# Attention with experts on one core: the chunk loop over three chunks, the output's inverse square root on Pool

**Trace summary.** How to read it: one execution, slowest core, us unless ns; L and a number is a source line. 1 busy time by engine, 2 the same in 40 slices (tenths; PEclk the granted TensorE clock), 3 DMA queues, 4 the chain that set the end, 5 groups by cost and what they waited for, 6 DMA issues and landing times.

```text
span 278.6 us, 4572 instructions
## 1 busy us (share of the span) xinstructions
PE 217.2 (78%) x1586; PEld 159.0 (57%) x1586; DVE 140.7 (51%) x431; ACT 75.9 (27%) x182; POOL 130.7 (47%) x156
## 2 busy tenths in 40 slices
PE   7599748885979797939987875989499879789700
PEld 2477625654566566539875762767456757467500
DVE  1932897999983828364413130323221433324696
ACT  2041203110101010113313141725521844512610
POOL 2043051276752475641774755365557534440471
PEclk9899977999798989888999998699979999999965
DMA  6959999000000020591179753032223202618912
GB/s 180 399 209 381 426 441 391 4 2 0 1 2 1 0 59 0 166 397 42 41 261 407 272 198 104 20 95 88 86 77 103 87 32 72 216 66 279 322 58 94
DMA packets 15702, 42.35 MB, mean 152 GB/s; under 512 B 2485, under 2 KB 10938, under 8 KB 14016
## 3 DMA queue, kind: packets, MB, share of 16 engines
q1 hardware_dynamic: 11792, 32.64, 31.3%
q0 software_dynamic: 3456, 8.92, 9.9%
q10 hardware_dynamic: 432, 0.50, 0.8%
HBM read 34.71 MB, written 7.86 MB: 153 GB/s over the span
## 4 chain that ended last, share of the span: by engine, by line
PE 44%; DVE 28%; another core or an unknown queue 11%; issue 6%; ACT 6%; POOL 2%; DMA 2%; ACTq 1%; DVEq 0%; POOLq 0%
PE bank L1320 8%; DVE x_sb L1100 4%; PE bank L1494 4%; PE bank L1184 4%; DVE w_mem L923 4%; PE bank L1333 3%; PE bank L1346 3%; PE bank L1199 2%; DVE w_mem L767 2%; DVE w_mem L771 2%; PE bank L1337 2%; PE bank L1300 2%; PE bank L1288 2%; PE bank L1261 2%
## 5 line engine op out<-in xcount | busy, mean ns | idle before, releaser
L1320 PE MATMUL bank<-xb_mem,w_mem 128*128 128x128 f32 x384 | 52.4, 289 | 8.7 <-issue 5.7
L676 POOL DMA_INDIRECT y_rows<-y_mem,codes x36 | 36.3, 1008 | 40.9 <-DVE y_mem L977 29.6
L1320 PEld LDWEIGHTS bank<-xb_mem,w_mem 128*128 128x128 f32 x384 | 48.7, 203 | 11.7 <-issue 11.6
L969 DVE TENSOR_TENSOR h_mem<-h_mem,bank 128x128 f32<-128x128 f32 x32 | 9.2, 288 | 63.3 <-ACT h_mem L527 34.9
L668 POOL DMA_INDIRECT xg_mem<-xn_rows,codes x36 | 35.3, 980 | 10.4 <-issue 10.1
L645 POOL TENSOR_SCALAR w_mem<-w_mem,cst 128x256 f32<-128x256 f32 x16 | 15.0, 946 | 42.7 <-ACT w_mem L500 32.9
L923 DVE TENSOR_TENSOR w_mem<-bank,w_mem 128x512 f32<-128x512 f32 x32 | 20.5, 683 | 12.1 <-PE bank L1199 12.1
L977 DVE COPY y_mem<-bank 128x256 f32<-128x256 f32 x36 | 13.9, 421 | 17.8 <-remote 10.4
L1199 PE MATMUL bank<-w_mem 32*128 32x256 f32 x128 | 18.1, 399 | 2.7 <-DVE w_mem L923 2.7
L1333 PE MATMUL bank<-w_mem,h_mem 128*128 128x256 f32 x64 | 17.4, 396 | 2.9 <-DVE y_mem L977 2.9
L1184 PE MATMUL bank<-w_mem 128*128 128x512 f32 x32 | 19.6, 745 | 0.0
(11 more groups left out here) (150 smaller groups left out, 348.4 us busy)
## 6 DMA issues: line engine op xcount, KB each, us to landing
w_mem<-w_exp_dram SPq DMA_DIRECT2D x3, 3456.0 KB, 22.0
w_mem<-w_exp_dram SPq DMA_DIRECT2D x7, 1152.0 KB, 7.5
w_mem<-y_rows SPq DMA_DIRECT2D x8, 512.0 KB, 7.9
x_sb<-x_dram SPq DMA_DIRECT2D x4, 256.0 KB, 5.6
w_mem<-w_qkvg_dram SPq DMA_DIRECT2D x2, 512.0 KB, 7.6
w_mem<-decay_dram SPq DMA_DIRECT2D x1, 1024.0 KB, 9.7
xn_rows<-w_mem SPq DMA_DIRECT2D x2, 512.0 KB, 3.1
xnt_rows<-w_mem SPq DMA_DIRECT2D x1, 1024.0 KB, 5.1
```

The lines of the kernel that those rows point to most:

```text
L676: nc.gpsimd.indirect_dma_start(y_rows, bass.IndirectOffsetOnAxis(ap=codes[:, c, 1:2], axis=0), ysb[:, k % YRING, :], None, bounds_check=RO ...
L1320: last = nc.tensor.matmul(ps_gu[j][:, m * P:(m + 1) * P], w[:, o:o + P], xbT[:, p % 2, (2 * g + j) * P:(2 * g + j + 1) * P], start=(g == 0 ...
```

**Timings so far.**

- median of three runs: 285.65 us (280.8 to 288.33)
- the profiled execution: its time, its span: 280.8 us, 278.6 us
- TensorE busy (granted clock over the span): 217.2 us, 78% (0.912)
- VectorE busy: 140.7 us, 51%
- Pool busy: 130.7 us, 47%
- ScalarE busy: 75.9 us, 27%
- chain that ended last, by engine: PE 44%, DVE 28%, another core or an unknown queue 11%, issue 6%, ACT 6%, POOL 2%

**Reference program.**

```python
xn = layernorm(x)                            # x: 2 x 512 tokens of 256 features
x = x + attention(xn) + experts(xn)

def attention(x):                            # 16 heads of 16
    q, k, v = heads(x @ wq.T), heads(x @ wk.T), heads(x @ wv.T)
    scores = (q @ k.T) * HD ** -0.5 * gamma[head] ** (i - j) * (i >= j)
    y = layernorm(scores @ v) * ln_w + ln_b
    return (y * silu(x @ wg.T)) @ wo.T

def experts(x):                              # 32 experts, top 4, inner size 192
    rw = softmax(top4(x @ router.T + b)) * 1.8
    routed = sum(rw[e] * (silu(x @ gate[e].T) * (x @ up[e].T)) @ down[e].T for e in top4)
    return routed + shared_expert(x)
```

**Patch.** The loop is put in a new order over three chunks: in turn t, chunk t has its scores and its values weighed, chunk t-1 its output normalised and gated, chunk t-2 its output projected and added. Scores of a chunk go to four banks at once. The transposed output is first copied to SBUF by ScalarE; VectorE takes its moments; Pool makes the inverse square root by a power and one Newton step (before: a shift and three Newton steps on VectorE); ScalarE applies scale and shift. Banks are dealt out anew: routing products go to the bank of the queries and keys, the keys' transposes and the gated output's transposes to that of the projected output. The last two chunks end in expert steps 0 to 2, and the first expert unit leaves the loop. The SyncE queue also waits for the last key transposes ahead of the tenth pair of weights.

```diff
-        ps_s = [ps_s0, ps_s1]
-        ps_xt, ps_gu, ps_dn, ps_og, ps_ot = [ps_qk, ps_vg], [ps_sg, ps_s0], [ps_s1, ps_y], ps_tr, ps_po
+        ps_s = [ps_s0, ps_s1, ps_sg, ps_tr]
+        ps_xt, ps_gu, ps_dn, ps_og, ps_ot = [ps_qk, ps_vg], [ps_s0, ps_s1], [ps_sg, ps_tr], ps_y, ps_po
...
+            sp.wait_ge(kt_ps, states_before(NT))
# ScalarE
+            def take_output_tokens(t):
+                act.wait_ge(yt_ps, t + 1)
+                nc.scalar.copy(ytok[:, t % 2, :], ps_y[:, D:2 * D]).then_inc(ytok_sb, 1)
+            def normalise_output(t):
+                act.wait_ge(nm_sb, t + 1)
+                if t >= 2:
+                    act.wait_ge(z_sb, t - 1)
+                nc.scalar.activation(yn[:, t % 2, :], ytok[:, t % 2, :], ACT.Identity, scale=yrstd[:, t % 2:t % 2 + 1],
+                                     bias=shift_y[:, t % 2:t % 2 + 1]).then_inc(yn_sb, 1)
...
             def expert_step(s):
-                if s + 1 < PAIRS:
+                if 0 < s < PAIRS - 1:
                     take_pair_tokens(s + 1)
...
-                if 0 < s < PAIRS:
+                if s < PAIRS:
                     gate_unit(2 * s)
+                if s == 0:
+                    take_output_tokens(NT - 1)
+                    take_transposed(NT - 2)
...
                     gate_unit(2 * s + 1)
+                if s == 0:
+                    normalise_output(NT - 1)
...
             for t in range(NT):
+                if t >= 1:
+                    take_output_tokens(t - 1)
                 if t + 1 < NT:
-                    take_projections(t + 1)
-                if t == NT - 1:
+                    take_queries_keys(t + 1)
+                else:
                     take_pair_tokens(0)
+                if t >= 2:
+                    take_transposed(t - 2)
+                if t + 1 < NT:
+                    take_values_gate(t + 1)
+                else:
+                    take_pair_tokens(1)
                 if t >= 1:
-                    take_transposed(t - 1)
-                if t == NT - 1:
-                    gate_unit(0)
+                    normalise_output(t - 1)
+                take_outputs(t)
...
# Pool
+            def output_scale(t):
+                s = slice(t % 2, t % 2 + 1)
+                pool.wait_ge(mo_sb, t + 1)
+                step(nc.gpsimd.tensor_tensor(yrstd[:, s], yvar[:, :], minus_half[:, :], ALU.pow))
+                step(nc.gpsimd.tensor_scalar(ynewton[:, :], yrstd[:, s], yrstd[:, s], yhalf[:, :], ALU.mult, ALU.mult))
+                step(nc.gpsimd.tensor_scalar(yrstd[:, s], ynewton[:, :], 1.5, yrstd[:, s], ALU.add, ALU.mult))
+                nc.gpsimd.tensor_scalar(shift_y[:, s], yrstd[:, s], ymv[:, 0:1], -1.0, ALU.mult, ALU.mult
+                                        ).then_inc(nm_sb, 1)
...
             mask_queries(0)
+            spread_values(0)
             for t in range(NT):
-                spread_values(t)
                 if t + 1 < NT:
                     mask_queries(t + 1)
+                if t >= 1:
+                    output_scale(t - 1)
+                if t + 1 < NT:
+                    spread_values(t + 1)
                 if t >= 1:
                     gate_output(t - 1)
...
+            output_scale(NT - 1)
             gate_output(NT - 1)
# VectorE
-            def normalise_output(t, between=()):
-                dve.wait_ge(yt_ps, t + 1)
-                step(nc.vector.bn_stats(ystats[:, :], ps_y[:, D:2 * D]))
+            def output_moments(t):
+                dve.wait_ge(ytok_sb, t + 1)
+                step(nc.vector.bn_stats(ystats[:, :], ytok[:, t % 2, :]))
                 step(nc.vector.bn_aggr(ymv[:, :], ystats[:, :]))
-                inverse_sqrt(yrstd[:, :], ymv[:, 1:2], var[:, 0:1], newton[:, 0:1], half_v[:, 0:1], between)
-                if t >= 2:
-                    dve.wait_ge(z_sb, t - 1)
-                nc.vector.tensor_scalar(yn[:, t % 2, :], ps_y[:, D:2 * D], ymv[:, 0:1], yrstd[:, :],
-                                        ALU.subtract, ALU.mult).then_inc(yn_sb, 1)
+                nc.vector.tensor_scalar(yvar[:, :], ymv[:, 1:2], EPS, None, ALU.add)
+                nc.vector.tensor_scalar(yhalf[:, :], ymv[:, 1:2], EPS, -0.5, ALU.add, ALU.mult).then_inc(mo_sb, 1)
...
             for t in range(NT):
+                for r in range(HG // 2):
+                    decay_scores(t, r)
+                if t == 0:
+                    take_logits()
+                if t % CPB > 0:
+                    update_state(t - 1)
+                if t >= 1:
+                    output_moments(t - 1)
...
+                if t >= 2:
+                    add_residual(t - 2)
                 if t % CPB < CPB - 1:
                     decay_keys(t)
...
# TensorE
             def route(t):
-                if t >= 1:
-                    pe.wait_ge(yn_sb, t)
+                pe.wait_ge(qk_sb, t + 2)
...
             def expert_step(s):
...
+                if s == 0:
+                    transpose_outputs(NT - 1)
+                    transpose_back(NT - 2)
...
             for t in range(NT):
                 more = t + 1 < NT
-                scores(t, 0)
+                scores(t)
+                if t % CPB > 0:
+                    chunk_products(t - 1)
                 if t >= 1:
                     transpose_outputs(t - 1)
+                if 1 <= t < NT - 1:
+                    project_qk(t + 1)
+                if not more:
+                    transpose_pair(0)
+                if t >= 2:
+                    transpose_back(t - 2)
+                if more:
+                    project_vg(t + 1)
+                    route(t)
+                else:
+                    transpose_pair(1)
+                if t >= 2:
+                    project_out(t - 2)
+                from_state(t)
+                weigh_values(t)
                 if t % CPB < CPB - 1:
                     transpose_keys(t)
...
```

More of the change, by code:

```diff
@@ L239, in build @@
         ystats = early(6)
+        yhalf = early(1)
+        ynewton = early(1)
+        yvar = early(1)
+        minus_half = early(1)
         ymv = early(2)
-        yrstd = early(1)
+        yrstd = early(2)
+        shift_y = early(2)
+        ytok = early(2, D)
         yn = early(2, D)
@@ L308, in build @@
         yt_ps = sem("yt_ps")
+        ytok_sb = sem("ytok_sb")
+        mo_sb = sem("mo_sb")
+        nm_sb = sem("nm_sb")
         vg_ps = sem("vg_ps")
@@ L496, in take_features, with take_queries_keys, take_values_gate @@
                                ps_s[u % 2][:, :].rearrange("p (g n) -> p g n", g=KT)).then_inc(xnT_sb, 1)
-            def take_projections(t):
+            def take_queries_keys(t):
                 act.wait_ge(qk_ps, t + 1)
                 nc.scalar.copy(qk[:, t % 2, :], ps_qk[:, :]).then_inc(qk_sb, 1)
+            def take_values_gate(t):
                 act.wait_ge(vg_ps, t + 1)
                 nc.scalar.copy(v[:, t % 2, :], ps_vg[:, 0:D]).then_inc(vg_sb, 1)
+                if t >= 3:
+                    act.wait_ge(z_sb, t - 2)
                 nc.scalar.activation(gate[:, t % 3, :], ps_vg[:, D:2 * D], ACT.Silu).then_inc(vg_sb, 1)
@@ L577, in _ @@
             take_features(0)
-            take_projections(0)
+            take_queries_keys(0)
+            take_values_gate(0)
             for u in range(1, NT // 2):
@@ L1013, in _ @@
             for t in range(NT):
-                decay_scores(t, 0)
-                decay_scores(t, 1)
+                for r in range(HG // 2):
[6 more added lines that the diff above has]
+                    output_moments(t - 1)
+                if t == T_RANK:
+                    take_ranks()
+                    assign_slots()
+                if t == T_RANK + 1:
+                    weigh_choices()
+                    one_hot_positions()
+                if t == T_RANK + 2:
+                    one_hot_blocks()
+                if t == T_INVERT:
+                    take_inverse()
+                    make_codes()
+                if t == T_EXPERT:
+                    take_block_experts()
+                if t >= 2:
+                    add_residual(t - 2)
                 if t % CPB < CPB - 1:
@@ L1018, in _, with finish_attention @@
                 if t == 0:
-                    take_logits()
-                if t >= 1:
[L1021 to L1030, removed]
-                    choose_experts()
[L1032 to L1048, removed]
+                    choose_experts()
+            def finish_attention(s):
+                if s == 0:
+                    output_moments(NT - 1)
+                    add_residual(NT - 2)
+                if s == 2:
+                    add_residual(NT - 1)
             for s in range(PAIRS + 1):
-                expert_step(s, (lambda: add_residual(NT - 1)) if s == 2 else None)
+                expert_step(s, lambda: finish_attention(s))
             def later(q):
@@ L1154, in route_ranks @@
                 for t in range(NT):
```

(84 more changed lines are left out.)

32 lines of the change are left out of this document (13 added, 19 removed).

**Forecast.** The loop was taken as bound by TensorE and VectorE waiting on each other, afterwards by TensorE. Gains of 14 us (chunks 1 to 6) and 3 us (chunk 7), less 2.5 us, gave about 14.5 us: 271 us, range 262 to 279 us.

**Effect.** The median of twelve runs fell from 285.17 us (280.06 to 288.33) to 277.51 us (272.35 to 279.64). The interval reaches to 0.9804, so these runs alone do not quite settle a gain of over 2%. In a later session the same kernel took 270.53 us (268.72 to 277.02) beside 283.3 us (280.98 to 285.95), a ratio of 0.9584 (0.9513 to 0.9655), which does. The profiled run took 272.35 us beside 280.8 us before.

What follows compares the result with a forecast made beforehand.

Steps and rivals of the forecast that it cites:

- the normalisation that the forecast was about: VectorE's 0.54 us normalisation of chunk t-1's output, which TensorE's routing and state products of chunk t had to await.
- the forecast's circle: Attention loop: TensorE's products wait for VectorE's normalisation through one shared PSUM bank; about 15 us of waits, none hidden.
- the forecast's 11 us: Predicted time per chunk, perhaps 11 us, once the loop is bound by TensorE; chunk 5 took 13.40 us before.
- where the forecast had 14: Predicted gain over chunks 1 to 6 of the loop: 2.3 us from each, 14 us.
- Nothing TensorE needs within a chunk is then made in the same chunk except the four decayed scores: Claim for the new loop: only the decayed scores are made in the same chunk, and projections hide them.
- TensorE's 10.4 us takes over: Routing chunks: VectorE, 12.02 us busy of 12.50 us, falls to about 9 us, so TensorE's 10.4 us binds.
- 3 us from chunk 7: Predicted gain in the loop's chunk 7, where 14.10 us held 9.85 us of TensorE work.
- The forecast's 14.10 us: Length the prediction took for chunk 7 before the change, holding 9.85 us of TensorE work.
- the give-back of 2.5 us behind the loop: Last chunk's normalisation lies behind two expert units, so Pool's next gathers start some 2.5 us later against the expert stage.
- the forecast's 14.5: Predicted total gain for the kernel: 14 + 3 - 2.5, about 14.5 us.
- The way to slower: Pool's power operation at, say, 4 us a chunk holds back scores; kernel near 290 us; chance of slower 0.06.

**Why the prediction was right in its direction and range, and where its sum missed.**

The forecast was 271 us (262 to 279), and 277.51 us (272.35 to 279.64) beside 285.17 was measured, a ratio of 0.9713 (0.9623 to 0.9804). In a later session it was 270.53 beside 283.3 us, 0.9584 (0.9513 to 0.9655).

**Main cause: the new order shortens the loop, by 14.4 us in the traces, and it does so by making TensorE's work there shorter.** That the order pays, and not the move of the inverse square root to Pool, two runs show. With the new order alone, the inverse square root left on VectorE, the kernel took 276.0 us beside 282.57. With the inverse square root on Pool alone, in the old order, it took 290.56 us, 3.15% slower. How the order pays, the traces show. TensorE was busy for 83.05 us of the loop before and for 68.89 us after, and idle for 21.25 and 21.0 us. The largest part, 8.9 us, is the scores: with four banks in place of two they are made in one go of sixteen matmuls (1.15 us) and no longer in two goes of eight (1.13 us each). The forecast named the four banks, but gave this no term in its sum. The second part goes with the normalisation that the forecast was about.

**Right in kind: TensorE no longer waits for VectorE's normalisation.** It had waited 14.0 us for it in the loop, and these waits are gone. More time than the waits went with them: the four projections of values and gate took 2.56 us soon after a wait of 1.68 us, in a turn at 0.87, and 1.88 us in the same turn of the new order, at 1.00; over the loop they fell from 17.7 to 13.5 us. So the forecast's circle was there, and turns 5 and 6 became bound by TensorE as it said: 9.40 and 9.50 us with TensorE busy for 9.11 and 8.53, below the forecast's 11 us by the shorter scores and the clock. Turns 1 to 6 gained 15.4 us where the forecast had 14. That these numbers are so near is in part luck, since the shorter scores were no term of the sum. No run keeps the new order with the scores in two goes, or gives the old order scores in one, so the two parts are not separated: with the old waits in place, shorter scores might only have made the waits longer.

**Missed: "Nothing TensorE needs within a chunk is then made in the same chunk except the four decayed scores".** Other waits took the place of the 14.0 us, so that the idle time in the loop stayed: 4.7 us for gathered tokens, 3.2 us for VectorE's scaled keys, 2.6 us for Pool's masks, and 2.7 us for ScalarE's copy of the weighed values, which stands in ScalarE's queue behind the normalisation of the chunk before. By that way the normalisation still holds TensorE up in turns 3 and 4 (0.81 and 1.87 us).

**Missed: "TensorE's 10.4 us takes over" in the routing turns.** Turns 2 and 3 took 15.80 and 10.90 us; VectorE was busy for 13.78 and 9.60 of them, TensorE for 11.23 and 8.47. The chain of turn 2 runs through VectorE's routing to 46.2 us, through TensorE's projections at a low clock (sixteen of them 3.62 us, where 1.95 us is usual), and then through Pool's masks of the queries: two masks that take 1.83 us alone took 4.93 us at 52.02, while VectorE ran a comparison of 4.42 us from 50.82 on. The masks are 13.0% of the loop's chain. Turns 1 and 2 together gained only 2.55 us; turns 3 to 6 made up for it with 12.85.

**Missed: "3 us from chunk 7".** The last turn became longer, 14.70 us for 12.15. (The forecast's 14.10 us for it were cut some 3 us further, past the loop's last matmul.) The transposes of the second expert pair's tokens now stand in it, and TensorE waited 4.72 us there for the gather. With the late weights left out the wait was 1.79 us, with them held back it was 2.25. So the weights lengthen this wait. Whether the end gains by holding them is not settled: four runs with them held have a median of 273.47 us, five without of 270.53, and at a granted clock of 0.916 a run of each took 266.12 and 270.53 us.

**About right: the give-back of 2.5 us behind the loop.** The gathers for the fifth pair start 9.0 us after the loop in place of 7.2, 1.8 us later; from the loop's end to the first down product it costs 0.7 us.

**Left out of the sum: the expert steps.** They were taken as they were, and took 116.27 us in place of 110.67. TensorE's idle time there hardly moved (19.4 and 18.7 us); 4.9 us are the same matmuls at a granted clock of 0.90 in place of 0.95. That is no fixed cost of the change: in another trace of the same kernel these steps took 112.41 us at 0.92. So the profiled gain of 8.1 us is 17.0 at the start of the last turn, less 2.6 in it, 0.7 behind it and 5.6 in the expert steps.

**The size.** Each run has a mean granted clock, and the runs of these two kernels are longer where it is lower. Lines through time against that clock (17 runs of the changed kernel, 20 of the one before) read 272.4 and 284.4 us at 0.90: 12.0 us at the same clock, near the forecast's 14.5. The runs of the changed kernel had a mean clock of 0.891 (0.887 in the first session), those before, all of later sessions, 0.904. At the slopes of these lines, 2.4 to 3.1 us for 0.01, the 0.017 between 0.887 and 0.904 are worth an estimated 4 to 5 us. This goes with the 7.7 us by which the medians of the first session differ. In the last session the two kernels ran side by side at 0.899 and 0.906; whether the lower clock follows from the new order isn't settled.

**The way to slower, a slow power on Pool, did not come.** The power takes 0.63 us, the four operations 1.5 us a chunk, not 4. In the old order, where Pool's result is needed within the same turn and Pool's masks stand behind it, the move to Pool did cost 8 us.

Open: what the shorter scores are worth without the rest of the order; what the move to Pool is worth inside the new order (273.1 and 272.4 us at a clock of 0.90 is no difference that these runs resolve); and a pause of ScalarE of 8.67 us that ends at 138.89 us in the first trace, for which the profile names no releaser within the core, while DMA was at a share of 1.00 (130 to 140 us).

**What to carry to other kernels.**

When two engines wait for each other once a turn, try a new order before making the serial string shorter: here the order with the string left at full length took 2.3% from the time, and the same string moved to another engine in the old order added 3.15%. When it pays, look at what became of the busy time and of the idle time, each by itself: here the waits that the change was made for went away, others took their place, and the time came from work that became shorter. Before taking an engine's busy time as the new floor, look at what a third engine does in the same turn under the load of the second. And compare kernels at equal granted clock where it varies from run to run: the runs of the kernel before lie 9 us apart along it.

**What the runs showed of the hardware.**

- Sixteen score matmuls of 32 rows each, on four groups of TensorE's 128 rows and into four banks, took 1.15 us; eight on two groups and into two banks took 1.13 us.
- Pool's operations stretch while VectorE runs a long operation on two SBUF operands: two masks took 4.93 us in place of 1.83, a 128x256 product 4.90 in place of 0.64, and each ended about its own duration after VectorE's operation did (the masks: 55.24 + 1.83 us against 56.95 measured; the product: 62.36 + 0.64 against 62.85). The Trainium skill, "SBUF — State Buffer", section "Who interferes with whom", says that a VectorE instruction with two SBUF inputs contends with a GpSimd instruction that reads SBUF, through a pair of shared ports that it calls an exclusive lock. The trace agrees: 4.93 us against 1.83.
- One-column operations on Pool took 0.63 (power), 0.34, 0.27 and 0.26 us.
- The granted clock of one turn differed between two traces of one kernel: the turn took 9.40 us at 1.00 after a pause of TensorE of 0.67 us, and 11.70 us at 0.74 after one of 2.30 us; scores right behind the pauses took 1.15 and 2.09 us, which are the levels of 2.4 and 1.2 GHz.
